# Two expert layers rebuilt as one block each, with their loads sent in order of use

### What does this kernel compute?

```python
x = x + _L0_xattn_ref(_layernorm(x), ctx_1024, ...)          # joint attention
x = x + _L0_attn_ref(_layernorm(x), ...)
x = x + _L0_ffn_ref(_layernorm(x), ...)                      # expert layer 1: sigmoid gate, shared expert
x = x + _L1_xattn_ref(_layernorm(x), ctx_1024, mask, ...)    # decoder, 6 layers
x = x + _L1_attn_ref(_layernorm(x), ...)
x = x + _L1_ffn_ref(_layernorm(x), ...)                      # expert layer 2: softmax router, no shared expert
x = x + _L2_xattn_ref(ctx_1024, ctx_1024, _layernorm(x), ...)
...
# expert layer 1, for every row: the two best of 8 experts, weighted, and a shared expert
scores = sigmoid(xf @ gate_w.T + gate_b)
top_scores, top_idx = top_k(scores, 2)
hdn = gelu(einsum('th,ehf->etf', xf, w1) + b1)
routed = einsum('te,eth->th', comb, einsum('etf,efh->eth', hdn, w2) + b2)
shared = (gelu(xf @ sw1 + sb1) @ sw2 + sb2) * 0.1
# expert layer 2: two norms ahead of the router
n = layer_norm(x, g1, be1); x = x + n + (n @ mix_w + mix_b)
res = x; n = layer_norm(x, g2, be2)
out = res + (two best of softmax(n @ router_w), silu experts)
```

### Which lines change?

`feature_major` keeps only the plain norm and turn, in two halves of four tiles. A new `expert_layer` holds a whole expert layer in one block. In layer 1 the shared expert's tiles start as soon as the logits are made, and ranks, the turned weights and the bias products stand between them. In layer 2 the sum of the first norm, its input and the mix is made in PSUM by identity products, and the second norm of one tile overlaps the next tile's statistics. Expert weights for the first free buffers are sent when the experts are known, ahead of the scatter's end. A callback `behind` sends the next stage's weights after the last result store, and layer 1 norms its output between the gathers, which replaces the decoder's own norm block. The first loads are reordered, and one decoder job moves to the end of its unit.

```diff
-        fill(E, "proj", [(proj[:], 0.0), (E.h[:], 0.0)])
-        send_for(E, "rows_zero", [(E.sorted_rows[b], E.h[:, 0]) for b in range(NBLK)])
-        first = [(const[:], A["const"]), (E.x[:], ...), (cols[:], A["cols"]), (small[:], A["small"]),
...
-        await_weights(E, "first")
+        send_for(E, "first", [(E.x[:], A["x"]...), (const[:], A["const"]), wq1, wk2T, wk1])
+        send_for(E, "L0x", [(E.ctx[:, 0], A["ctx"][0]), wv2, wv1, (L0x_wo, ...)] + rows(E.rA, 0, ["L0_xattn_bo"]))
         fill(E, "proj", [(proj[:], 0.0), (E.h[:], 0.0)])
+        await_weights(E, "first")
+        def send_later():        # called behind the third row load of the first stage
+            send_for(E, "L0a", [(gamma_sb[:], A["gamma"]), (cols[:], A["cols"])] + L0a + L0a_rows)
+            send_for(E, "later", [...] + [(E.sorted_rows[b], E.h[:, 0]) for b in range(NBLK)])
...
+            expert_layer(E, "l0f", ..., shared=(0.1, COL_AT["L0_ffn_sb1"][0], E.rB[:, 0]), behind=lambda: send_for(E, "layer0", layer0), norm_to=E.h)
...
+                for g in range(NG + 1):
+                    if g < NG:
+                        turn_rows("rows", g)
+                    if g:
+                        logits(g - 1)
...
+                for n in range(N + 1):
+                    if n < N:
+                        up(n)
+                    if T:
+                        if n == 1:
+                            ranks()
+                        elif n == 3:
+                            turn_comb()
+                        elif n in (4, 5, 6):
+                            for q in {4: (0, 1), 5: (2,), 6: (3,)}[n]:
+                                expert_bias(q)
...
+                def mixed(g):
+                    o = ps[:, MIXED[g % 4], 0:D]
...
+                    mm(o, E.c("ident"), E.z[:, g], start=True, stop=False)
+                    mm(o, E.c("ident"), n_sb[:, g], start=False, stop=False)
+                    mm(o, E.c("ident"), mix_b, start=False, stop=False)
...
+                    if norm_to is not None:
+                        link(v.bn_stats(stats[:, g, 0:6], E.x[:, g]))
...
-        [("n", None, "act"), ("S1q", None, "dve"), k_job(2), ("S1k", None, "act"), k_job(3)],
+        [("S1q", None, "dve"), k_job(2), ("S1k", None, "act"), k_job(3), ("n", None, "act")],
         [("q", None, "act"), k_job(4), ("Y", None, "dve")],
```

More of the change, by code:

```diff
@@ L609, in context_attention @@
         placed = []
-        if it >= U and it % U == LAG:
+        if it >= U and it % U == LAG + 1:
             placed.append((it // U - 1, "Y", None, "dve"))
@@ L1377, in _ @@
             def _(pe):
[L1378 to L1389, removed]
@@ L1390, in _ @@
                 for g in range(NG):
-                    pe.wait_ge(s["n_ready"], g + 1 + (NG if pre else 0))
+                    pe.wait_ge(s["n_ready"], g + 1)
                     for c in range(DC):
-                        last = tr(ps[:, g, c * P:(c + 1) * P], n_sb[:, g, c * P:(c + 1) * P], E.c("ident"))
+                        last = nc.tensor.transpose(ps[:, g, c * P:(c + 1) * P], n_sb[:, g, c * P:(c + 1) * P], E.c("ident"))
                     last.then_inc(s["nT_psum"], 1)
[L1395 to L1415, removed]
@@ L1448, in _ @@
                 link = chain(dve, s["dve_step"])
[L1450 to L1456, removed]
+                for tiles in HALVES:
+                    for g in tiles:
+                        last = v.bn_stats(stats[:, g, 0:6], E.x[:, g])
                     link(last)
-                    for g in range(NG):
+                    for g in tiles:
@@ L1691 @@
 MLP_SIGNALS = "up_done hid_ready sil_ready down_done added load_a load_b dve_step var_ready added_eps power_ready"
-class Route:
-    pass
-def routing(E, st, tag):
-    r = Route()
-    sb = lambda name, shape, dt=F32: st.enter_context(E.nc.sbuf_tensor(f"{tag}_{name}", [P] + shape, dt))
-    r.place, r.weight, r.expert = sb("place", [2, NG], I32), sb("weight", [2, NG]), sb("expert", [NBLK], I32)
-    r.rows = sb("route_n", [NG, D])
-    r.scattered, r.gathered = E.scattered, E.gathered
-    return r
@@ L1708, in sparse_mixture, with expert_layer @@
-def sparse_mixture(E, tag, w12, b1, r, func, nT, shared=None):
+def expert_layer(E, tag, w12, b1, func, gating, pre=None, shared=None, behind=None, norm_to=None):
     nc, ps = E.nc, E.ps
     T = NG if shared is not None else 0
+    N = T + NBLK
+    gw, gb, kind, comb, b2 = gating
+    HALVES = [range(0, NG // 2), range(NG // 2, NG)]
+    TURNS, MIXED, LOGITS, RANKS, COMB, Y = ([0, 1] if pre else [0, 1, 2, 3]), [2, 3, 6, 7], 4, 5, 4, 6
+    LAG = len(MIXED) + 1
+    turns = [(k, i - lag) for i in range(NG + LAG) for k, lag in (("mix", 0), ("rows", LAG)) if 0 <= i - lag < NG] if pre else [("rows", g) for g in range(NG)]
+    turn_number = {job: n for n, job in enumerate(turns)}
@@ L1756, in _ @@
                         sp.dma_start(E.sorted_out[b - 2], y[:, b % 2]).then_inc(s[f"y_stored_{b % 2}"], 16)
+                if behind:
+                    behind()
                 for k in range(2):
@@ L1762, in _, with turn_rows @@
                 mm, tr = nc.tensor.matmul, nc.tensor.transpose
+                def turn_rows(kind, g):
+                    n = turn_number[kind, g]
+                    pe.wait_ge(s["n_ready"], g + 1 + (NG if pre and kind == "rows" else 0))
+                    if n >= len(TURNS):
+                        pe.wait_ge(s["taken"], n - len(TURNS) + 1)
+                    for c in range(DC):
+                        last = tr(ps[:, TURNS[n % len(TURNS)], c * P:(c + 1) * P], n_sb[:, g, c * P:(c + 1) * P], E.c("ident"))
+                    last.then_inc(s["turned"], 1)
@@ new lines, in mixed @@
+                def mixed(g):
+                    o = ps[:, MIXED[g % 4], 0:D]
+                    if g >= 4:
+                        pe.wait_ge(s["z_added"], g - 3)
+                    mm(o, E.c("ident"), E.z[:, g], start=True, stop=False)
+                    mm(o, E.c("ident"), n_sb[:, g], start=False, stop=False)
+                    mm(o, E.c("ident"), mix_b, start=False, stop=False)
+                    pe.wait_ge(s["taken"], turn_number["mix", g] + 1)
+                    for c in range(DC):
+                        last = mm(o, n1T[:, c, g * P:(g + 1) * P], mix[:, c], start=False, stop=c == DC - 1)
+                    last.then_inc(s["mix_done"], 1)
@@ new lines, in logits, with ranks @@
+                def logits(g):
+                    pe.wait_ge(s["taken"], turn_number["rows", g] + 1)
+                    for c in range(DC):
+                        last = mm(ps[:, LOGITS, g * NE:(g + 1) * NE], nT[:, c, g * P:(g + 1) * P], gw[:, c], start=c == 0, stop=c == DC - 1)
+                    if g == NG - 1:
+                        last.then_inc(s["logits_done"], 1)
+                def ranks():
+                    pe.wait_ge(s["chosen"], 1)
+                    flat = both[:].rearrange("p g e -> p (g e)")
+                    mm(ps[:, RANKS, 0:NG * NE], E.c("before"), flat, start=True, stop=False)
+                    for g in range(1, NG):
+                        mm(ps[:, RANKS, g * NE:NG * NE], E.c("ones"), flat[:, 0:(NG - g) * NE], start=False, stop=g == NG - 1)
+                    for g in range(NG):
+                        last = mm(ps[:, RANKS, NG * NE:(NG + 1) * NE], E.c("ones"), both[:, g], start=g == 0, stop=g == NG - 1)
+                    last.then_inc(s["ranked"], 1)
@@ new lines, in turn_comb, with expert_bias @@
+                def turn_comb():
+                    pe.wait_ge(s["comb_ready"], 1)
+                    for g in range(NG):
+                        last = tr(ps[0:NE, COMB + g // 4, g % 4 * P:(g % 4 + 1) * P], comb[:, g], E.c("ident"))
+                    last.then_inc(s["combT_psum"], 1)
+                def expert_bias(q):
+                    pe.wait_ge(s["combT_ready"], 1)
+                    if q >= 2:
+                        pe.wait_ge(s["b2_taken"], q - 1)
+                    for r in range(2):
+                        last = mm(ps[:, COMB + q % 2, r * D:(r + 1) * D], combT[:, 2 * q + r], b2, start=True, stop=True)
+                    last.then_inc(s["b2_done"], 1)
@@ L1799, in down @@
                     for m in range(FC):
-                        last = mm(ps[:, 6 + n % 2, 0:D], hid[:, n % 2, m], w[:, m], start=m == 0, stop=m == FC - 1)
+                        last = mm(ps[:, Y + n % 2, 0:D], hid[:, n % 2, m], w[:, m], start=m == 0, stop=m == FC - 1)
                     last.then_inc(s["down_done"], 1)
+                if pre:
+                    for i in range(NG + LAG + 1):
+                        if i < NG:
+                            turn_rows("mix", i)
+                        if 0 <= i - 1 < NG:
+                            mixed(i - 1)
+                        if 0 <= i - LAG < NG:
+                            turn_rows("rows", i - LAG)
+                        if 0 <= i - LAG - 1 < NG:
+                            logits(i - LAG - 1)
+                else:
```

(97 more changed lines are left out.)

447 lines of the change are left out of this document (222 added, 225 removed).

### What does the profiler show before the change?

How to read it: one execution, slowest core, us unless ns; L and a number is a source line. 1 busy time by engine, 2 the same in 40 slices (tenths; PEclk the granted TensorE clock), 3 DMA queues, 4 the chain that set the end, 5 groups by cost and what they waited for, 6 DMA issues and landing times. The chain is left out here.

```text
span 4821.1 us, 104294 instructions
## 1 busy us (share of the span) xinstructions
PE 4121.2 (85%) x43410; PEld 3131.6 (65%) x43410; DVE 2635.7 (55%) x5604; ACT 1862.3 (39%) x5080; POOL 301.6 (6%) x562
## 2 busy tenths in 40 slices
PE   6987993999999999999999997669588777777767
PEld 4765882777777777777777775458355577555535
DVE  2435112677777777777777764721367545244445
ACT  1221220444444444444444443212266444254423
POOL 0000101000000000000000000010211000000000
PEclk9998896999999999999999998769799788888878
DMA  3110483001101101111111100048445200100000
GB/s 126 66 59 3 147 302 105 28 32 43 45 32 43 54 26 46 49 31 41 49 40 32 48 28 9 2 160 305 143 146 160 75 0 0 32 27 19 10 1 11
DMA packets 116918, 310.49 MB, mean 64 GB/s; under 512 B 29352, under 2 KB 75625, under 8 KB 92017
## 3 DMA queue, kind: packets, MB, share of 16 engines
q1 hardware_dynamic: 113392, 295.61, 18.0%
q0 software_dynamic: 3072, 8.39, 0.5%
HBM read 289.01 MB, written 14.94 MB: 63 GB/s over the span
## 5 line engine op out<-in xcount | busy, mean ns | idle before, releaser
L2353 ACT ACTIVATE layers_probs<-banks,layers_negmax 128x257 f32<-128x257 f32 x768 | 357.6, 471 | 998.3 <-DVE layers_negmax L2233 998.3
L2077 PE MATMUL banks<-ctx_tiles,weights_a 128*128 128x257 f32 x1536 | 407.2, 388 | 25.3 <-ACT layers_nT L2327 25.3
L2083 PE MATMUL banks<-weights_a,ctx_tiles 128*128 128x256 f32 x1536 | 379.4, 380 | 0.0
L2077 PEld LDWEIGHTS banks<-ctx_tiles,weights_a 128*128 128x128 f32 x1536 | 271.0, 191 | 79.1 <-ACT layers_nT L2327 33.7
L2083 PEld LDWEIGHTS banks<-weights_a,ctx_tiles 128*128 128x128 f32 x1536 | 285.3, 191 | 35.1
L2233 DVE TENSOR_REDUCE layers_negmax<-banks 128x2 f32<-128x514 f32 x384 | 262.3, 683 | 71.0 <-PE banks L2138 71.0
L2213 DVE TENSOR_TENSOR layers_V<-banks,rows_a 128x256 f32<-128x256 f32 x384 | 160.3, 418 | 192.9 <-PE banks L2083 187.0
L2138 PE MATMUL banks<-layers_KT,layers_qblk 32*64 32x257 f32 x3072 | 256.0, 403 | 10.7 <-ACT layers_probs L2353 8.2
L2146 PEld LDWEIGHTS banks<-const,layers_probs 128*128 128x128 f32 x1536 | 162.0, 141 | 149.2 <-issue 149.1
L2146 PE MATMUL banks<-const,layers_probs 128*128 128x128 f32 x1536 | 253.3, 288 | 0.0
L2358 ACT COPY layers_pT<-banks 128x512 f32<-128x512 f32 x384 | 223.6, 582 | 3.3 <-PE banks L2146 3.3
(11 more groups left out here) (704 smaller groups left out, 8384.2 us busy)
## 6 DMA issues: line engine op xcount, KB each, us to landing
ctx_tiles<-in_ctx SPq DMA_DIRECT2D x65, 1028.0 KB, 5.0
weights_a<-in_L_w SPq DMA_DIRECT2D x44, 1024.0 KB, 5.1
l2x_B<-positions SPq DMA_DIRECT2D x32, 1280.0 KB, 5.9
weights_b<-in_L_w SPq DMA_DIRECT2D x32, 1024.0 KB, 6.4
weights_c<-in_L_w SPq DMA_DIRECT2D x16, 1024.0 KB, 7.0
weights_b<-in_L_xattn_w SPq DMA_DIRECT2D x12, 1024.0 KB, 7.4
l0x_key_rows<-in_ctx_rows SPq DMA_DIRECT2D x32, 256.0 KB, 2.6
ctx_tiles<-in_ctx_keys SPq DMA_DIRECT2D x32, 256.0 KB, 2.7
```

What stands on the lines that cost most here:

```text
L2077: last = mm(o[:, 0:LK], ca_wk[:, c, m * P:(m + 1) * P], E.ctx[:, tile % 2, c, j * LK:(j + 1) * LK], start=c == 0, stop=c == DC - 1)
L2083: last = mm(o[:, 0:D], E.ctx[:, tile % 2, c, first:first + P], ca_wv[:, c], start=c == 0, stop=c == DC - 1)
L2353: a(probs[:, cc, j, t], ps[:, t, 0:LK], ACT.Exp, bias=negmax[:, k % 2, t:t + 1], accum_out=totals[:, cc, t, j:j + 1]).then_inc(s["exp_done ...
```

### How fast was the old version?

| what | us |
|---|---|
| time before, median of 3 runs | 4819.04 (4812.34 to 4822.43) |
| profiled execution: its own time | 4823.21 |
| profiled execution: span | 4821.1 |
| TensorE matmul busy in the span | 4121.2 (85%) |
| first matmul of the kernel | 42.20 |
| expert layer 1: first statistics to last addition | 454.70 to 764.88 |
| last addition of layer 1 to first decoder matmul | 764.88 to 811.84 |
| expert layer 2: first statistics to last addition | 3086.55 to 3409.97 |
| last addition of layer 2 to first VectorE work of the next stage | 3409.97 to 3425.20 |

### What happened to the run time?

The edit saved 3.0% of the run time.

The changed kernel takes 4678.50 us (median of 4 runs, 4667.40 to 4679.78) against 4820.74 us (4 runs, 4812.34 to 4822.97) of the kernel before beside it: a ratio of 0.9703, with a 95% interval of 0.9684 to 0.9722. The profiled execution took 4678.92 us and has a span of 4677.1 us, 144.0 us less than before.

What follows compares the result with a forecast made beforehand. The prediction took the kernel as TensorE-bound only in full flow, with the change acting on seams between stages; 25 + 25 + 40 + 28 + 8 + 15 = 141 us gave 4678 us, with 4648 to 4712 us 8 times in 10.

Steps and rivals of the forecast that it cites:

- The start: Before the first matmul, which waited until 42.20 us: with five loads ahead expected near 17 us, 25 us gained.
- The front of the first expert layer: First expert layer: shared products start near 469 instead of 502.22 us, about 8 us of other work among them; gain 25 us.
- The hand-over behind the first expert layer: Last gathered addition to the decoder's first matmul: of 47 us of norms, weights and barriers 7 stay, 40 us gained.
- The second expert layer: First statistics to first routed block, 112 us: fewer VectorE passes and a pipelined second norm save about 28 us.
- the hand-over behind it, 8 and 6.3: Hand-over after the second expert layer, 16 us in the table: 8 us more gained.
- The extra identity products, feared at half clock: Second expert layer: the extra identity products run at half clock and limit the saving of about 28 us.
- The decoder: Decoder: TensorE waits 25.3 us for a copy of the normalised rows; the reordered job gives back about 15 us.
- The forecast's route to a slower kernel: Decoder: query product right behind its own copy, 3.5 us wait in 48 steps, 168 us, about 4846 us; chance of slower 0.02.

### Why was the prediction right in its total, and wrong in two of its terms?

The forecast was 141 us less, 4678 us; measured were 4678.50 us. That the total agrees so closely is luck: an error of 23 us in its terms met 26 us that it hadn't counted. What it had right is the mechanism of most of the gain, the seams between stages.

**The main cause.** The kernel became faster because TensorE stands still for less time between stages, and hardly because it has less to do: 144.0 us of span fell away, and only 20.1 us of matmul time. Four seams carry 110.5 us of it: the start (25.3), the front of the first expert layer (14.3, of which 4.7 are shorter busy time, as its mean granted clock rose from 0.91 to 0.95), the hand-over behind it (38.7) and the second expert layer up to its last result (32.3). A fifth place, one line in a late context attention, carries 22.0, and there it is mostly the clock of TensorE and not idle time: 17.6 us of the 20.1.

**The start, 25 us forecast, 25.3 measured.** The first matmul waited for loads that it didn't need, behind 23 stores. With the loads in order of use it comes at 16.93 instead of 42.20 us, and the stretch behind it grew by only 1.4 us. 5.61 MB were moved before it instead of 11.40, with the DMA engines at 0.89 and 0.82 of their time. No run undid this part alone.

**The front of the first expert layer, 25 us forecast, 14.3 measured.** Ranks, turning and bias products are the small products of the routing; the shared tiles are the products of the expert that every row passes. The mechanism held: the first shared product comes 13.8 us behind the first statistics instead of 47.5, and with ranks, turning and bias products put ahead of the shared tiles again the front was 12 us longer. The step that failed is the size: about 8 us of small products were counted as moved among the shared tiles, and nothing for what those tiles now run beside. They run beside GpSimd's 16 indirect scatters, which send the rows sorted by expert to HBM, and in the second half of these TensorE's stream breaks up. With two scatters instead of sixteen the stretch to the first routed product fell from 88.6 to 79.2 us; before the change it was 102.5, so without the hole the front would have gained 23.3 us, near the 25 forecast. In the kernel before TensorE ran its last routing product 12 us after the first scatter and then had none for 5.6 us, so that trace didn't show the hole. Weight loads in flight were the nearest suspect, and aren't the cause: sent after the scatter, they left the stretch at 88.1 us.

**The hand-over behind the first expert layer, 40 us forecast, 38.7 measured.** From the last addition to the decoder's first matmul 4.9 us remain where 7 were forecast, of 47.0. The gathers became 3.4 us longer, 28.0 instead of 24.7, because the next weights load beside them: with those weights sent after the block they took 24.7 us again and the whole stretch was 17.4 us longer. The Trainium skill, page "DMA: Bandwidth & Descriptors", section "Issuing engines are not separate DMA queues", states that transfers started by different engines run on the same 16 DMA engines and interleave; the gathers' 3.4 us agree with that. Of the 38.7 us, 17.4 are thus the early sending; the other 21 stand beside the statistics moved between the gathers and the norm block that is gone, which no run undid alone.

**The second expert layer, 28 us forecast, 32.3 measured, and the hand-over behind it, 8 and 6.3.** The routing ended earlier by more than was counted: the last placed index (the place of a row in the sorted list) comes 53.7 us after the first statistics instead of 87.9, and the first norm's rows reach TensorE 11.9 us after them instead of 18.8. The extra identity products, feared at half clock, took 1.06 us a pair in the first tile and 0.59 us in the next ones. The weights that are sent ahead of the scatter's end bought nothing here: from the last placed index to the first routed up product it was 28.5 us before and is 28.6 after. The wait of 3.2 us for weights ahead of that product is gone, but the first turn of the sorted rows came 27.3 us behind the index instead of 24.5. For the hand-over the forecast started from 16 us where its table has 15.2. No run undid a part of this layer.

**The decoder, 15 us forecast, 1.0 measured.** The step that failed took a wait in the table (25.3 us for the copy of the normalised rows) as time that the stream would get back. The moved job took that wait away, and TensorE then waited 22.4 us, as many times, for the turned query weights. With the job order put back the wait of 25.6 us returned, the other went, and the stretch was 2274.8 us, against 2271.9 to 2273.8 in the six traces with the new order. The forecast's route to a slower kernel, 3.5 us in each of 48 steps, a size that no row gave, didn't come up either: that stretch became no longer.

**What was left out, 22.0 us.** The diff moves the output product of each tile in the late context attention one unit later. The trace of before had its sign, 8 waits of up to 5.3 us for the turned attention rows, 34.7 us in all, but the prediction didn't look at that stage. With the line alone put back the stage took 417.2 instead of 396.0 us, and the kernel 4702.67 instead of 4678.50. But the 22 us are not these waits less some rest: the wait for the probabilities grew by 15.4 us (22.2 to 37.6), other waits appeared, and all idle time of TensorE in the stage fell by only 4.4 us. The other 17.6 us came from the clock. After the first of these waits, 5.34 us long, the granted clock was at 0.50 (1.2 GHz), and the 32 output products took 634 ns each (median). With waits of at most 1.9 us around that place the clock stayed at 1.00 (2.4 GHz), and these products take 379 ns. The mean of the stage rose from 0.84 to 0.90, so that the same 2624 products took 306.1 instead of 323.7 us. With the line put back the clock was 0.84 and the busy time 322.8 us again.

**What stays open.** The two last stages are 6.1 us shorter. TensorE's idle time in them fell by 3.3 us, of which 2.2 are its wait for the first normalised rows (8.4 to 6.2), which fits the norm that now comes in two halves. Its busy time fell by 2.8 us, to 149.1; in four further traces with the same code of these stages it was 150.7 to 157.1 us, so this part isn't shown to be the change's. A stage varies by some microseconds from run to run (the late context attention took 395.3 to 399.9 us in six kernels with the same code of it), so that part of the 6.1 may be spread.

### What carries over to other kernels?

Price a seam by two instructions, the last of one stage and the first matmul of the next, and go through every line of the diff: the line that looked smallest was worth more than the decoder's whole reordering. A wait in the table isn't what its removal gives. In a stream where several engines take turns, ask who is late next (25.3 us became 22.4 and gave 1 to 3). And compare busy time and granted clock of the stage beside its waits: where waits of 5 us became shorter ones, idle time fell by 4.4 us and busy time by 17.6. When work is moved into an idle time, look at what else runs in that time, as it may not bear company: shared products beside a scatter lost 9.4 us.

### What did the runs show of the hardware that was not expected?

While GpSimd issues a run of indirect scatters (16 of them, 1.27 us apart, 460 to 480 us), TensorE runs without a gap for 11 us and then gets one to three products every 1.4 us or so until the scatters end. With the weight loads sent late the gaps began 13 us behind the first scatter, and with the shared tiles behind the routing 18 us behind it. It is so with a DMA share of 1.00 and of 0.28, with shared up and down products and with small turning products, and not with two scatters. The granted clock of 1.00 (the 2.4 GHz level) fell to 0.50 (1.2 GHz) in that hole: two stretches of 4 us had 1.86 and 1.79 us of work, the second at a mean of 0.70, and the third was at 0.50. The 12 products at the hole's end took 4.95 us where 16 take 3.62.

How the scatters do this wasn't settled. The queue q8, whose packets the page lists as "instruction", delivered packets near 442, 458 and 488 us in the kernel after, near 436, 452, 484 and 500 with the late loads, near 436 and 476 with the shared tiles behind the routing, and near 440, 456, 478 and 496 us with two scatters: the long gaps of 30, 32 and 40 us stand around the holes. Which engine's instructions these are isn't shown. That fits an engine that runs short of instructions, but the gap may as well follow from the engine standing still, and no run tells the two apart. The Trainium skill, page "Runtime: NRT & Kernel Launch", section "Instruction fetch mechanics", says that each sequencer fetches its next page of instructions by its own DMA queue and that the cost of crossing into it is "mostly hidden"; no run here shows whether it was hidden in the hole.
